# A GNN kernel's indirect scatter and gather: GpSimd's loops written out, index copies dropped

## What was changed

GpSimd's two loops are unrolled in full: all 98 slabs of the scatter and all 98 of the gather are separate instructions. The slots and the copies into them are gone, with the semaphores that went with them; each indirect DMA takes its indices (and the scatter its counts) from the arrays that stay in SBUF. The waits for the slab two before remain. The DMAs, their order, their indices and their targets are the same. `indices_of` and `counts_of` are views of the first and second part of a slab's words, as before.

```diff
--- before.py
+++ after.py
@@ -107,31 +107,18 @@
 
 
     assert first % 2 == 0 and count % 2 == 0
-    slots = ctx.enter_context(nc.sbuf_tensor(f"cell_slots_{first}", [P, 2, BLOCK_WORDS], I32))
-    copied = ctx.enter_context(nc.semaphore(f"cells_copied_{first}"))
-    held = WaitHolder(nc, ctx, pool, f"slab_turns_{first}")
     landed = mem["landed"]
-
-    def slab(pair, slot, again):
-        if again:
-
-            pool.wait_ge(landed[slot], pair * (16 * SLAB) + first // 2 * (16 * SLAB))
-            held.take()
-        nc.gpsimd.tensor_copy(slots[:, slot], mem["cells"][:, bass.ds(pair * 2 + (slot + first), 1), :]
-                              .rearrange("p one w -> p (one w)")).then_inc(copied, 1)
-        pool.wait_ge(copied, pair * 2 + (slot + 1))
-        held.take()
+    indices, counts = indices_of(mem["cells"]), counts_of(mem["cells"])
+    for s in range(first, first + count):
+        slot = s % 2
+        if s >= first + 2:
+
+            pool.wait_ge(landed[slot], 16 * SLAB * (s // 2))
         for j in range(SLAB):
             nc.gpsimd.indirect_dma_start(
                 out=dram["counts"],
-                out_offset=bass.IndirectOffsetOnAxis(ap=indices_of(slots[:, slot])[:, j:j + 1], axis=0),
-                in_=counts_of(slots[:, slot])[:, j:j + 1], in_offset=None).then_inc(landed[slot], 16)
-
-    for slot in range(2):
-        slab(0, slot, False)
-    with pool.Fori(1, count // 2) as pair:
-        for slot in range(2):
-            slab(pair, slot, True)
+                out_offset=bass.IndirectOffsetOnAxis(ap=indices[:, s, j:j + 1], axis=0),
+                in_=counts[:, s, j:j + 1], in_offset=None).then_inc(landed[slot], 16)
     for slot in range(2):
         pool.wait_ge(landed[slot], 16 * SLAB * ((first + count) // 2))
 
@@ -1305,7 +1292,6 @@
         def sem(name):
             return ctx.enter_context(nc.semaphore(name))
 
-        index_slots = sb("table_index_slots", [P, 2, SLAB], I32)
         cap_slots = sb("cap_slots", [P, 2, SLAB], F32)
         rows = sb("gathered", [P, 2, SLAB, FEAT], F32)
         best = sb("best", [P, 2, SLAB, FEAT], F32)
@@ -1315,7 +1301,6 @@
         last = sb("last_turned", [P, P], F32)
         joined = sb("joined", [P, P + 1], F32)
         fixed = sb("run_in_maxima", [P, FEAT], F32)
-        copied = sem("table_index_copied")
         slot_read = [sem("gathered_read_0"), sem("gathered_read_1")]
         gathered = [sem("gathered_0"), sem("gathered_1")]
         consts = sem("max_constants")
@@ -1331,25 +1316,15 @@
 
         @block.gpsimd
         def _(pool):
-            held = WaitHolder(nc, ctx, pool, "gather_turns")
-
-            def gather(pair, slot, again):
-                if again:
-                    pool.wait_ge(slot_read[slot], pair)
-                nc.gpsimd.tensor_copy(index_slots[:, slot, :],
-                                      mem["table_index"][:, bass.ds(pair * (2 * SLAB) + slot * SLAB, SLAB)]).then_inc(copied, 1)
-                pool.wait_ge(copied, pair * 2 + (slot + 1))
-                held.take()
+            for s in range(SLABS):
+                slot = s % 2
+                if s >= 2:
+                    pool.wait_ge(slot_read[slot], s // 2)
                 for j in range(SLAB):
+                    edge = s * SLAB + j
                     nc.gpsimd.indirect_dma_start(
                         out=rows[:, slot, j, :], out_offset=None, in_=dram["table"],
-                        in_offset=bass.IndirectOffsetOnAxis(ap=index_slots[:, slot, j:j + 1], axis=0)).then_inc(gathered[slot], 16)
-
-            for slot in range(2):
-                gather(0, slot, False)
-            with pool.Fori(1, SLABS // 2) as pair:
-                for slot in range(2):
-                    gather(pair, slot, True)
+                        in_offset=bass.IndirectOffsetOnAxis(ap=mem["table_index"][:, edge:edge + 1], axis=0)).then_inc(gathered[slot], 16)
 
             for slot in range(2):
                 pool.wait_ge(written[slot], 16 * (SLABS // 2))
```

## The program it belongs to

```python
# first network, five steps
m = h @ w
agg = jax.ops.segment_sum(m[src], dst, num_segments=n_nodes)
gi = agg @ gru_wih.T + gru_bih
gh = h @ gru_whh.T + gru_bhh
...
# second network
hw = jnp.einsum('ni,rio->rno', h, weight)
msg = hw[rel, src] + bias[rel]
agg = jax.ops.segment_max(msg, dst, num_segments=n)
in_deg = jax.ops.segment_sum(jnp.ones((msg.shape[0],), dtype=jnp.int32), dst, num_segments=n)
agg = jnp.where((in_deg > 0)[:, None], agg, 0.0)
out = hw[-1] + agg + bias[-1]
```

## Where the time went without the edit

| what | us |
|---|---|
| measured time, median of 3 | 6422.51 |
| profiled execution, own time | 6425.98 |
| its span | 6424.2 |
| GpSimd busy | 3173.5 |
| scatter's 1568 indirect DMAs on GpSimd: busy, idle before them | 1552.4, 553.8 |
| gather's 1568 indirect DMAs on GpSimd: busy, idle before them | 1508.7, 549.8 |
| of the scatter's idle time: behind another DMA (1470 gaps), longest gap | 473.4, 2.8 |
| of the gather's idle time: behind another DMA (1470 gaps), longest gap | 472.9, 2.2 |
| TensorE idle for counts from HBM | 1174.7 |
| VectorE idle for gathered rows | 1423.6 |

### Its profile

One profiled execution on the slowest core, in us unless ns is written; L12 is line 12 of the kernel. 1 busy time (PEld: TensorE's weight loads), 2 busy tenths in 40 slices (PEclk: granted clock), 3 DMA queues, 4 the chain that ended last, 5 costly groups with the idle time before them and its releaser, 6 DMA issues. The chain is left out here.

```text
span 6424.2 us, 34309 instructions
## 1 busy us (share of the span) xinstructions
PE 2158.6 (34%) x10027; PEld 1129.0 (18%) x10027; DVE 1892.9 (29%) x3466; ACT 373.7 (6%) x584; POOL 3173.5 (49%) x3397
## 2 busy tenths in 40 slices
PE   0112542210122132599999999830000000000000
PEld 0111531100011011244444444410000000000000
DVE  9988973000000000011111111442222222222222
ACT  0100001000000000011111111310000000000000
POOL 0006777777777777300000000037777777777776
PEclk9555556555566566799999999975555555555555
DMA  9200000110211122477767777333333333333333
GB/s 429 124 26 17 0 0 20 40 40 0 64 57 40 40 80 80 112 239 221 235 219 243 232 226 234 132 128 102 95 102 96 101 101 96 102 95 102 95 102 88
DMA packets 544674, 731.70 MB, mean 114 GB/s; under 512 B 112421, under 2 KB 495014, under 8 KB 529270
## 3 DMA queue, kind: packets, MB, share of 16 engines
q1 hardware_dynamic: 440630, 540.43, 25.3%
q0 software_dynamic: 101984, 106.70, 7.1%
q10 hardware_dynamic: 2016, 84.02, 3.0%
HBM read 513.74 MB, written 217.20 MB: 114 GB/s over the span
## 5 line engine op out<-in xcount | busy, mean ns | idle before, releaser
L125 POOL DMA_INDIRECT scratch_counts<-cell_slots x1568 | 1552.4, 990 | 553.8 <-issue 473.4
L1344 POOL DMA_INDIRECT gathered<-scratch_table,table_index_slots x1568 | 1508.7, 962 | 549.8 <-issue 472.9
L920 PE MATMUL banks<-counts_window,m_parts 128*128 128x512 f16 (+1 forms) x6370 | 1351.6, 373 | 1188.6 <-DMA counts_window<-scratch_counts 1174.7
L1386 DVE SCALAR_TENSOR_TENSOR best<-best,cap_slots,gathered 128x128 f32<-128x128 f32 x1568 | 553.2, 353 | 1475.8 <-DMA gathered<-scratch_table,table_index_slots 1423.6
L920 PEld LDWEIGHTS banks<-counts_window,m_parts 128*128 128x128 f16 x6370 | 606.5, 99 | 1930.0 <-DMA counts_window<-scratch_counts 943.6
L1339 POOL COPY table_index_slots<-table_index 128x16 int32 (+1 forms) x98 | 20.2, 206 | 1596.0 <-ACTq L1301 1595.5
L1088 DVE SCALAR_TENSOR_TENSOR difference<-banks,packed,gate_r 128x512 f32<-128x512 f32 (+1 forms) x65 | 46.8, 719 | 2265.1 <-ACT gate_z L1004 2265.1
L1414 PE MATMUL banks<-identity,all_through_spread 128*128 128x128 f32 x1 | 0.5, 474 | 2092.0 <-DVE all_through_spread L1397 2092.0
L1414 PEld LDWEIGHTS banks<-identity,all_through_spread 128*128 128x128 f32 x1 | 0.2, 184 | 2092.2 <-DVE all_through_spread L1397 2092.2
L750 PE MATMUL banks<-one_hot_low,one_hot_high 128*64 128x128 bf16 x1536 | 183.8, 313 | 135.8 <-DVE one_hot_high L695 135.8
L492 POOL IOTA spare_cells<- 128x2048 int32 x1 | 1.8, 1835 | 453.7 <-POOLq L142 453.7
(11 more groups left out here) (232 smaller groups left out, 1888.8 us busy)
## 6 DMA issues: line engine op xcount, KB each, us to landing
counts_window<-scratch_counts SPq DMA_DIRECT2D x60, 3200.0 KB, 11.9
counts_window<-scratch_counts SPq DMA_DIRECT2D x60, 3072.0 KB, 11.5
scratch_maxima<-best SPq DMA_DIRECT2D x98, 1024.0 KB, 4.4
scratch_counts<-zeros ACTq DMA_DIRECT2D x13, 6272.0 KB, 99.6
scratch_counts<-cell_slots POOLq DMA_INDIRECT x1568
scratch_table<-table_rows SPq DMA_DIRECT2D x49, 512.0 KB, 2.6
gathered<-scratch_table,table_index_slots POOLq DMA_INDIRECT x1568
counts_window<-scratch_counts SPq DMA_DIRECT2D x5, 800.0 KB, 5.6
```

Of the source, the lines that this page charges most:

```text
L125: nc.gpsimd.indirect_dma_start(out=dram["counts"], out_offset=bass.IndirectOffsetOnAxis(ap=indices_of(slots[:, slot])[:, j:j + 1], axis=0) ...
L920: last = mm(psum[:, SUMS, :width], parts[t % 2][:, k, i, :], counts[:, k, :width], start=(k == 0 and i == 0), stop=(k == TILES - 1 and i = ...
L1344: nc.gpsimd.indirect_dma_start(out=rows[:, slot, j, :], out_offset=None, in_=dram["table"], in_offset=bass.IndirectOffsetOnAxis(ap=index_s ...
L1386: v.scalar_tensor_tensor(out=best[:, slot, j, :], in0=before, scalar=cap_slots[:, slot, j:j + 1], in1=rows[:, slot, j, :], op0=ALU.min, op ...
```

## A guess before measuring

The prediction took GpSimd to bound the scatter and the gather; dropping the copies and their waits would save 71 + 67 = 138 us, 6422.5 - 138 = 6284 us. It forecast 6285 us, range 6255 to 6325.

## On the chip

New time over old: 0.9732, so faster.

The changed kernel takes 6248.7 us (median of 4, 6245.0 to 6256.5) against 6421.7 us (6419.0 to 6423.8): ratio 0.9732, 95% interval 0.9716 to 0.9749, 173 us faster.

The account below looks back on a forecast made before the run.

Parts of the forecast that it names:

- GpSimd sets the pace in the scatter and the gather: Scatter and gather: TensorE idles for counts, VectorE waits on each slab; GpSimd's savings of 71 and 67 us shorten the kernel.
- the whole 0.7 us: Slab bounds: dropping copy and wait cuts the gap to 0.30 us, saving 0.73 us (scatter) and 0.69 us (gather) each.
- a DMA stays as long as it was: Scatter and gather: unrolling takes nothing off a DMA; 16 x 1.26 us a slab stay, as the finish stage suggests.
- The sum: Scatter 97 x 0.73 = 71 us plus gather 97 x 0.69 = 67 us: 138 us off 6422.5, giving 6284 us.
- The rival that was named: Straight code in both stages: some 77 more pauses of 1.9 us cost 146 us, giving 6430 us; chance of slower 0.04.

Follow-up runs that it names:

- run 98: Not a run label: "run" is a verb here. The kernel with 98 copies is the changed kernel plus idle scatter copies, 6284.8 us (0.9786).

## Looking back

### Why the prediction was right in its path and too small in its size

**Where the time is made.** The prediction said that GpSimd sets the pace in the scatter and the gather, that TensorE and VectorE wait for it, and that what GpSimd saves there reaches the end one to one. That held. On one chip GpSimd's copies and gaps fell by 75.4 us in the scatter and 69.1 us in the gather, its DMAs by 13.4 and 14.8 us; the sum of 172.7 us agrees with the 172.1 us measured. (6.3 of the 75.4 us are a single stretched copy, and belong to the DMAs, as told below.)

**The main cause.** Of those 172 us, 102 us are not the copies and not the loops. The kernel before puts an increment of a semaphore that nothing waits on behind each wait of GpSimd, so that a wait on a register's value has an instruction of its own. Behind the copy of a slab it stands between the copy's end and the next DMA, where nothing hides it. With the loops written out and the copies kept, but the increments dropped, the kernel took 6313.6 us instead of 6415.7 us, and the DMA followed the copy after 0.27 us instead of 0.78 us. With the increments put back into that same straight code it took 6424.2 us against the kernel before at 6427.9 us on its chip, and the gap was 0.79 us again. The other 70 us come with the copies: 6313.6 us with them, 6243.6 us without. By the traces, 28 us of these are copies and gaps, and 40 us are longer DMAs.

**The loop itself.** The prediction put down no gain for writing out the loops, and that held: straight code with copies and increments ran at 0.9995 of the kernel before (0.9985 to 1.0004), and a gather in a loop without copies took 1990.8 us against 1990.7 us written out. (That kernel as a whole took 6382.7 us, because its scatter, which wrote the same cells in every slab, was 141 us longer; its scatter says nothing of the loop.) In that loop the register wait and its increment stand behind no copy, and the next DMA starts 0.3 us after the last as everywhere else. But the prediction named the wrong cause for most of what goes at a slab's bound: it put the whole 0.7 us down to the copy and the wait for it. The size was right because the row of the trace holds both and the change removes both, but about 0.5 us of it was the increment. Written out without the increments, the kernel gains 102 us with all its copies; written out with them, nothing. Whether the increments could go while the loops stay was not tried.

**The step that failed: a DMA stays as long as it was.** The sum took 0.95 us and 0.30 us for each DMA as given and put nothing down for a shorter one, because the last stage, 49 indirect DMAs in straight code that read resident indices, showed the same numbers. But that stage was read in a kernel that has the copies, and it changes with them: on one chip the gather's DMAs follow each other at 1.2575 us with a copy in each slab and at 1.2482 us without, and the last stage, whose code the change doesn't touch, goes from 1.256 to 1.249 us. In sum the DMAs became 34.5 us shorter, which is all of the 35 us that the forecast lacked. 28 us of it are the 9 ns of each of the 2 x 1568 DMAs; the rest lies in the longer ones, such as the first behind each copy (0.97 us in the gather, against 0.95 us for the others). The gaps and copies came out at 138 us, just what the sum had for them, once one copy is set apart: beside a VectorE operation of 6.69 us it took 6.50 us instead of 0.2 us, and in the changed kernel a DMA is stretched there in its place.

**What makes the DMAs longer.** It goes with the copies and not with the loops: on one chip the gather's DMAs follow each other at 1.2483 us with the loops kept and no copies, and at 1.2572 us with the loops written out and the copies kept. With the 98 copies put back into the scatter alone, and nothing waiting for them, it is 1.2557 us in the gather and 1.256 us in the last stage, against 1.2485 and 1.249 us with the copies' arrays merely reserved. One copy ahead of the gather did not do it, nor did reserving the arrays, nor reading the indices from a small array that was filled once. So it goes with kernels that run 98 or more copies, and it shows also 1.6 ms behind the last of them. Whether it is a state of the engine or a property of the program that contains them is open. A state that many copies build up would not explain it by itself: a DMA takes 0.97 us instead of 0.96 us from the scatter's first slab on, when one copy has run.

**The rival that was named.** The prediction's way to a slower kernel was that pauses of 2.2 us, once every 112 DMAs in the loop, would come every 30 in straight code. They came as often as before: 13 in the gather in both, 2.2 us in the loop and 2.1 us in straight code, and in the scatter after the same DMAs too. The instruction queue carries 43 packets instead of 21 and this costs nothing that shows. The Trainium skill, "Runtime: NRT & Kernel Launch", section "Instruction fetch mechanics", says that a sequencer streams straight code in 16 KiB blocks at a cost that is mostly hidden; by that the trace agrees, with 0.30 us between DMAs in both forms. The same section of the Trainium skill names the fetch after a taken branch as one reason why kernels prefer full unrolling, but for targets outside the current window alone; this loop of some 40 instructions a turn shows none of it, 1990.8 against 1990.7 us.

### What to carry to other kernels

Look at what stands between a producer's end and its consumer on one in-order engine: there the semaphore increment added 0.5 us to every slab, while the same instruction straight behind a DMA, with the next DMA to follow, added nothing that could be measured. When the gap is longer than the copy and a plain wait need (0.78 us here against 0.27 us), look for the extra instruction before rewriting the loop around it. If an estimate rests on another stage of the same kernel being the same, remember that it was read in a kernel that still has what is to be removed; it shows the form of the code, and not what goes with the removed work everywhere else.

### What the runs showed of the hardware

- A semaphore increment issued by GpSimd between the wait for a copy and a software DMA costs 0.5 us (gap 0.27 us without, 0.79 us with it); behind a wait that follows a DMA it costs nothing that can be measured (gather 1990.8 us with it, 1990.7 us without).
- GpSimd's indirect DMAs of 128 indices in the gather took 0.944 us (median) in the kernel without these copies and 0.952 us in the kernel with 196 on one chip, and 0.947 us with a single copy against 0.955 us with 196 on another. With 98 copies in the scatter alone it was 0.952 us, 1.6 ms behind the last copy. The mechanism is open.
- A GpSimd copy that nothing waits for, between two indirect DMAs, takes 0.2 us and adds 0.05 us to the gaps.
- Beside each of three VectorE TENSOR_TENSOR operations of 6.69 us (128x6272 float32) one GpSimd instruction is stretched: an indirect DMA to 6.3 to 7.4 us, a copy of 0.2 us to 6.5 us. Beside the two TENSOR_REDUCE operations of the same 6.69 us none is.
- GpSimd pauses every 112 indirect DMAs for 1.5 to 2.2 us, in a loop and in straight code, at the same DMAs; in the scatter some are longer, up to 4.7 us in the changed kernel. With all slabs writing the same cells of HBM seven of the scatter's were 17 to 23 us.
